# The first output product of each group: from step 30 to step 2 of the next iteration

**Trace summary.** One profiled execution on the slowest core, in us unless ns is written; L12 is line 12 of the kernel. 1 busy time (PEld: TensorE's weight loads), 2 busy tenths in 40 slices (PEclk: granted clock), 3 DMA queues, 4 the chain that ended last, 5 costly groups with the idle time before them and its releaser, 6 DMA issues. The chain is left out here.

```text
span 544.4 us, 10244 instructions
## 1 busy us (share of the span) xinstructions
PE 477.8 (88%) x3088; PEld 376.7 (69%) x3088; DVE 427.9 (79%) x1350; ACT 385.2 (71%) x1049; POOL 371.6 (68%) x316
## 2 busy tenths in 40 slices
PE   3878979997999799979997999799979997999681
PEld 3767756765887678657865887588758875887461
DVE  5897787568888787878787788778887788688885
ACT  3552287466888787888788788877886788688740
POOL 0644747437688858785887688767876777687067
PEclk9999899998999899999999999999999999799797
DMA  7540046536879787879777977787859766877564
GB/s 292 180 114 26 2 95 139 115 72 134 193 129 150 145 180 125 148 142 195 137 142 145 194 137 146 138 189 143 151 120 203 133 124 113 174 130 123 104 195 154
DMA packets 197701, 77.17 MB, mean 142 GB/s; under 512 B 172816, under 2 KB 189840, under 8 KB 197520
## 3 DMA queue, kind: packets, MB, share of 16 engines
q1 hardware_dynamic: 197216, 75.54, 67.8%
q10 hardware_dynamic: 432, 1.00, 0.5%
HBM read 24.60 MB, written 2.10 MB: 49 GB/s over the span
## 5 line engine op out<-in xcount | busy, mean ns | idle before, releaser
L684 ACT ACTIVATE probsHL<-bank,rinv 128x128 f16<-128x128 f32 (+3 forms) x256 | 135.2, 528 | 65.0 <-ACT bank L673 50.4
L1062 DVE SCALAR_TENSOR_TENSOR probsHL<-bank,rinv,probsHL 128x128 f16<-128x128 f32 (+3 forms) x256 | 139.7, 546 | 40.2 <-ACT probsHL L684 38.9
L818 POOL TENSOR_TENSOR ql<-q,qh 128x512 fp32r<-128x512 f32 x64 | 82.7, 1293 | 96.2 <-ACT qh L667 96.1
L1054 DVE CUSTOM_DVE_ANT_0 bank<-bank,mask 128x128 f32<-128x128 f32 (+3 forms) x256 | 125.6, 491 | 25.7 <-PE bank L507 25.7
L673 ACT ACTIVATE bank<-bank,nmax 128x128 f32<-128x128 f32 (+3 forms) x256 | 128.5, 502 | 8.0 <-DVE nmax L1054 7.4
L507 PE MATMUL bank<-kTh,qh 128*128 128x128 f32 (+3 forms) x256 | 94.1, 368 | 7.4 <-DVE probsHL L1062 6.6
L792 POOL TENSOR_TENSOR q<-q,CQ 64x512 f32<-64x512 f32 x60 | 76.8, 1279 | 17.3 <-DMA qs<-q 12.0
L507 PE MATMUL bank<-kTl,qh 128*128 128x128 f32 (+3 forms) x256 | 83.9, 328 | 0.0
L507 PE MATMUL bank<-kTh,ql 128*128 128x128 f32 (+3 forms) x256 | 83.6, 327 | 0.0
L795 POOL TENSOR_TENSOR q<-q,qs 64x512 f32<-64x512 f32 x60 | 77.0, 1283 | 4.7
L793 POOL TENSOR_TENSOR qs<-qs,SQ 64x512 f32<-64x512 f32 x60 | 77.0, 1284 | 0.0
(11 more groups left out here) (122 smaller groups left out, 868.7 us busy)
## 6 DMA issues: line engine op xcount, KB each, us to landing
Wbuf<-in_wp SPq DMA_DIRECT2D x64, 144.0 KB, 3.1
qs<-q SPq DMA_DIRECT2D x120, 64.0 KB, 2.5
Wbuf<-in_wp SPq DMA_DIRECT2D x64, 112.0 KB, 3.0
xin<-in_x SPq DMA_DIRECT2D x8, 256.0 KB, 5.4
probsT<-probsHL SPq DMA_TRANSPOSE x128, 4.0
Wbuf<-in_x SPq DMA_DIRECT2D x1, 2048.0 KB, 10.8
out<-acc SPq DMA_DIRECT2D x8, 256.0 KB, 2.0
Wbuf<-in_wb SPq DMA_DIRECT2D x1, 1024.0 KB, 8.4
```

Source lines behind the costliest of these rows:

```text
L684: act.activation(PN[n // 2 % 4][:, f:f + w], sBank[n % NS][:, 0:w], ACT.Identity, scale=rinv[:, n // 2 % 4, n % 2:n % 2 + 1]).then_inc(s_p ...
L818: pool.tensor_tensor(ql[u % 4][:, :], q32[u % AHEAD][:, :], qh[u % 4][:, :].bitcast(f32), ALU.subtract)\
L1054: dve.tensor_tensor_reduce(sBank[n % NS][:, 0:w], sBank[n % NS][:, 0:w], mask[:, S - w:S], 1.0, -MASKED, ALU.add, ALU.min, nmax[:, n % 8:n ...
L1062: dve.scalar_tensor_tensor(out=dst[:, f + w:f + 2 * w], in0=sBank[n % NS][:, 0:w], scalar=rinv[:, n // 2 % 4, n % 2:n % 2 + 1], in1=dst[:, ...
```

**Old kernel.**

| | before |
|---|---|
| median of 3 runs (lowest to highest) | 545.88 us (544.63 to 547.28) |
| the profiled execution: time / span | 546.18 us / 544.4 us |
| TensorE matmul busy | 477.8 us (88%) |
| VectorE busy | 427.9 us (79%) |
| ScalarE busy | 385.2 us (71%) |
| GpSimd busy | 371.6 us (68%) |
| mean granted TensorE clock | 0.961 |

**Computes.**

```python
xn = layernorm(x)
q = rms_norm(xn @ wq_a.T) @ wq_b.T            # 32 heads of 128 + 64 (rotary)
kv = xn @ wkv_a.T                             # 64 latent + 64 rotary
k_nope, v = split(rms_norm(kv[..., :64]) @ wkv_b.T)
scores = (q_nope . k_nope + q_pe . k_pe) * scale      # causal
s = (softmax(scores) @ v).reshape(b, s, 32 * 128) @ wo.T
g = silu(xn @ W_base.T + b_base + top2_lora(xn))
out = x + s * g
```

**Patch.** The list of steps at which output products stand changes from 30, 2, 5, 6, 10, 13, 16, 18 to 2, 5, 6, 10, 13, 16, 18, 20, all in the iteration after the group's own. Product 0 gets a wait for the second merged weight of its group. The drain after the last iteration does eight products, not seven, and VectorE applies the gate to a tile after the drain of the next one.

```diff
-    if s in OUT_STEPS and (it or s >= SPI - 2):
-        out.append(("out", NT * (it if s >= SPI - 2 else it - 1) + OUT_STEPS.index(s)))
+    if s in OUT_STEPS and it:
+        out.append(("out", NT * (it - 1) + OUT_STEPS.index(s)))
...
-OUT_STEPS = [30, 2, 5, 6, 10, 13, 16, 18]
+OUT_STEPS = [2, 5, 6, 10, 13, 16, 18, 20]
 M_STEPS = [21, 25]
 PV_STEPS = [1, 4]
...
-DRAIN = [("out", NT * (NI - 1) + t) for t in range(1, NT)]
+DRAIN = [("out", NT * (NI - 1) + t) for t in range(NT)]
...
             def out_project(it, ot):
                 g, t = ot // NT, ot % NT
                 dst = ring_slot(it, ("out", ot))
+                if t == 0:
+                    pe.wait_ge(s_drained, W(it, DR["M", GP * g + GP - 1], DPI))
                 if t % NQ == 0:
                     pe.wait_ge(s_o, W(it, OPI * (g + 1) - 1 + t // NQ, OPI))
...
                 drain(0, item)
                 if j == 2:
                     low_latent_out(0, NO - 1)
-                apply_gate(j)
-                if j == 2:
+                if j >= 1:
+                    apply_gate(j - 1)
+                if j == 3:
                     for t in range(NT - GV, NT):
```

**Forecast.** TensorE was taken to set the pace: 3.2 us earlier at step 2, less 1.45 at step 20, about 1.7 us in each of seven iterations, 12 us, taken as 13 with some clock gain: 533 us (525 to 542).

**Effect.** Change in run time: +1.8%.

| | before | after |
|---|---|---|
| median | 545.77 us (544.63 to 547.28) | 555.32 us (553.78 to 558.34) |
| ratio after / before, 95% interval | | 1.0178 (1.0149 to 1.0208) |
| the profiled execution's span | 544.4 us | 551.9 us |
| mean granted TensorE clock | 0.961 | 0.962 |

What follows compares the result with a forecast made beforehand.

Steps and rivals of the forecast that it cites:

- The wait at step 30 goes: Step 30: the output product's wait for VectorE's split of the latent output, 20.7 us in nine pieces, mostly vanishes.
- Part of it comes back at step 31 and two scores later, through VectorE's low parts: Scores of step 31 start near 294.6, 2.9 us earlier; two scores later TensorE waits for the low part ending 297.98.
- The product at step 2 is reached at 299.7, not 302.87, and the 3.2 us of head start last: TensorE reaches step 2's product 3.2 us earlier; less 1.45 paid at step 20, about 1.7 us an iteration is won.
- The moved product costs 1.45 us at step 20: Step 20, where TensorE is the limit: the same 1.45 us of matmuls as at step 30 is paid.
- The clock gain: After step 30's wait the clock falls to 0.72 for 6 us, 1.7 us lost; if it holds, limit 4.1 us.
- The strongest way to the other side: VectorE waits split the idle time, clock falls, steps 16 to 21 add bank waits: about 551 us; chance of slower 0.04.

**Why the prediction was wrong.**

The forecast was 533 us (525 to 542) against 545.8 before; measured were 555.3. It was added up as 3.2 us that TensorE is earlier at step 2, less 1.45 for the moved product, in each of seven iterations, with a little for the clock. In the traces an iteration became 1.4 us longer.

**The main cause.** The 2.4 us for which TensorE stood still at step 30 were not lost time for the DMA side. SyncE, which issues every DMA of the loop, has twelve reloads of weights, four transposes of probabilities and two rotary swaps (DMAs that reorder the rows of a query) to issue in steps 26 to 33; during TensorE's pause it went on issuing, and the 16 DMA engines were busy for 0.98 of it (kernel before, 293.66 to 296.04). Without the pause TensorE arrives early and waits for the same DMAs, directly or through GpSimd, ScalarE and VectorE: averaged over six iterations, steps 28 to 31 became 4.1 us shorter (1.45 of them the moved product itself) and steps 0 to 10 became 4.4 us longer. That this comes from the crowd of reloads, and not from VectorE or ScalarE alone, is shown by moving only the reloads to steps 1 to 12: the changed kernel went from 555.3 to 542.3 us with all instructions of the four compute engines unchanged, while the kernel before got slower by the same move, from 545.3 to 551.4. The moved product then costs its full price: with product 0 left out of the loop altogether, at the old place of the reloads, the kernel took 544.7 us, 10.6 less than the changed one and no more than noise below the 545.3 of the kernel before on the same chip. What in the crowd holds the others up is open in part: halving the number of reload DMAs won nothing in sum (554.7 us), and an eighth of their bytes won 8.4 us of the changed kernel's time but left it 6.5 us behind the kernel before with the same small reloads.

**The wait at step 30 goes.** Right. TensorE waited 20.7 us for the split latent output, and 3.4 us now, all in one wait. Steps 30 and 31 are 4.2 us shorter: the stall, the product's own 1.45 us and what the slow clock had cost there, less a new wait of 0.94 us.

**Part of it comes back at step 31 and two scores later, through VectorE's low parts** (a score waits until VectorE has written the low part of the probabilities five scores before). Right, and of the size forecast: 0.94 us at step 31 and 0.62 us at step 1 an iteration. For the first the forecast had 0.95 us, from the end of the scores at 293.65 to 294.6.

**The product at step 2 is reached at 299.7, not 302.87, and the 3.2 us of head start last.** This is the step that failed. In the changed kernel that product started at 305.69; the same iteration starts its step 28 4.73 us later there, and less that it is 300.96. The missing 1.3 us are a 0.88 us wait at step 1 for transposed probabilities and about 0.35 us by which the scores of step 2 took longer at half the clock. The estimate followed TensorE and VectorE and had no term for the DMAs, as if each left when its data is ready. The transposes and the swaps don't: the swap of step 31 left 3.5 us after its data was there. And the estimate ended at step 2, as though two kernels with the same order from there on kept their distance. In this iteration the head start was 1.9 us at the product, 0.7 at step 3, and on average it was gone by step 10. What was late on SyncE was still travelling: by the swaps to GpSimd (waits of 2.0 and 2.2 us an iteration, 0.3 and 1.4 before), to ScalarE (1.2 us at step 5, 1.5 us at step 9), to VectorE, and so to a shared bank of TensorE at step 8 (0.8 us). At step 9 TensorE waited for a transpose once more (0.4 us).

**The moved product costs 1.45 us at step 20.** Right: 1.5 us an iteration, by the kernel with product 0 left out. Step 20 itself grew by 2.4 us, of which 0.76 are a wait for its bank, but steps 24 and 25 gave 1.25 us back.

**The clock gain.** Wrong. The old loss after step 30 went, but the clock now falls after the new pauses. The windows of the changed kernel over steps 30 to 1, step 2, and steps 3 to 9 (granted clock in the third column from the end):

```profile
297.78:304.88 7.10, 4.61 (x29) 3.25 (x29) 5.65 (x19) 6.41 (x20) 6.15 (x5) 1.00 0.86 184
304.88:308.25 3.37, 3.37 (x12) 2.79 (x10) 2.28 (x9) 2.88 (x8) 2.40 (x3) 0.50 1.01 229
308.25:320.69 12.44, 11.94 (x88) 9.79 (x87) 10.14 (x34) 9.14 (x27) 7.82 (x7) 1.00 0.95 180
```

TensorE, busy 4.61 of 7.10 us in short pieces, was then granted half speed (1.2 of 2.4 GHz) for step 2, and product 0, which now stands there, took 2.6 us instead of 1.45. Summed over windows of each step, what was missing to the full clock came to 1.7 us of an iteration before and 2.0 after. With the reloads moved as well it was 0.0, though the waits at steps 31 and 1 for VectorE's low parts were still there; how much of that kernel's 13 us is the clock was not separated. The mean of the clock (0.961 and 0.962) hid that the loss had only moved.

**The strongest way to the other side** (the pause breaks into several waits on VectorE, the clock falls all the same, and the shared banks at steps 16 to 21 add waits) had the waits on VectorE and the clock right. Of its banks, a wait of 0.76 us did appear at step 20, but steps 24 and 25 made up for it, and steps 11 to 19 took 14.4 us in both kernels. It had no DMAs either, so its 551 us were too low. It was given 4 chances in 100, far too few for a change that only moves work out of a pause nobody had searched for other users.

**What to carry to other kernels.**

A stall on the busiest engine may be the time in which a queue that feeds everything catches up. Before its removal is priced, list the DMA issues around it and compare each with the moment at which its data was ready; where they leave late and back to back, the stall may come back somewhere else, as it did here. Such a change may want the queue's background transfers moved with it: here the two together were 3 us faster than the original, while each alone was slower, by 9.6 and by 6.0 us.

**What the runs showed of the hardware.**

- In the changed kernel issuing a DMA took SyncE 0.33 to 1.5 us for a reload (median 0.53 and 0.58 for the two kinds) and 1.2 to 2.7 us for a transpose (median 1.5). The transpose's time is not constant: with reloads of twice the size around it, it rose from 1.61 to 2.50 us at the same place.
- In the changed kernel, halving the number of reload DMAs (554.7 against 555.3 us) bought nothing that can be measured, an eighth of their bytes 8.4 us, another place for them 13 us.
- The clock fell to 0.50 after a stretch in which TensorE was busy 65% in pieces, with no single pause over 0.92 us in the iteration shown. Before the change it fell after a pause of 2.38 us (0.72 over the next 6 us). So several short pauses did what one longer one had done. Waits of 0.94 and 0.62 us alone, in the kernel with the reloads moved, did not: the clock stayed at 1.00.
